# A graph layer with eight experts on one core: second expert layer with slots as rows, weight splitting on VectorE alone

**Profile.** How to read it: one execution, slowest core, us unless ns; L and a number is a source line. 1 busy time by engine, 2 the same in 40 slices (tenths; PEclk the granted TensorE clock), 3 DMA queues, 4 the chain that set the end, 5 groups by cost and what they waited for, 6 DMA issues and landing times.

```text
span 707.6 us, 14040 instructions
## 1 busy us (share of the span) xinstructions
PE 629.3 (89%) x4512; PEld 561.5 (79%) x4512; DVE 549.3 (78%) x1245; ACT 336.4 (48%) x718; POOL 161.2 (23%) x182
## 2 busy tenths in 40 slices
PE   2999999999999999953378999999999999999993
PEld 2877777877867777741258899999999999999992
DVE  4499999999655656549877959798897979798851
ACT  1522111111254333323016758686886968586841
POOL 4500000000000000010013404445361625345341
PEclk9699999999999999975558999999999999999997
DMA  8900000000001111043043564957667695949511
GB/s 228 262 3 1 0 0 0 0 0 0 2 7 52 49 38 58 29 161 134 0 153 118 195 233 124 306 201 238 228 223 243 206 304 178 309 150 278 181 23 22
DMA packets 43934, 87.37 MB, mean 123 GB/s; under 512 B 2509, under 2 KB 2672, under 8 KB 43907
## 3 DMA queue, kind: packets, MB, share of 16 engines
q1 hardware_dynamic: 40367, 80.80, 34.3%
q0 software_dynamic: 3072, 6.13, 4.2%
q10 hardware_dynamic: 468, 0.10, 0.1%
HBM read 78.85 MB, written 8.18 MB: 123 GB/s over the span
## 4 chain that ended last, share of the span: by engine, by line
PE 55%; DVE 24%; issue 10%; DVEq 3%; ACT 3%; DMA 1%; POOL 1%; SPq 0%; ACTq 0%; POOLq 0%
PE bank L795 17%; PE bank L796 12%; PE bank L667 6%; PE bank L578 5%; PE bank L550 3%; DVE pre L1537 3%; DVE parts L1499 3%; DVE hid L1512 3%; PE bank L526 2%; DVEq L1161 2%; PE bank L598 2%; PE bank L593 2%; DMA raw_qk<-in_L_mix_W_qkv_dram 1%; DVE key1h L1142 1%; DVE slot1h L1483 1%
## 5 line engine op out<-in xcount | busy, mean ns | idle before, releaser
L1014 ACT ACTIVATE parts<-raw 128x512 fp32r<-128x512 f32 x256 | 142.3, 618 | 32.6 <-PE bank L796 30.3
L795 PE MATMUL bank<-xgT,parts 128*128 128x376 f32 x512 | 151.5, 339 | 3.2 <-DVE pre L1537 1.8
L795 PE MATMUL bank<-hid,parts 128*128 128x376 f32 x512 | 152.0, 338 | 1.4 <-DVE pre L1537 1.4
L796 PE MATMUL bank<-xgT,parts 128*128 128x256 f32 x512 | 143.9, 281 | 0.0
L796 PE MATMUL bank<-hid,parts 128*128 128x256 f32 x512 | 143.9, 281 | 0.0
L1499 DVE TENSOR_TENSOR parts<-raw,parts 128x512 fp32r<-128x512 f32 x192 | 122.8, 681 | 24.2 <-ACT parts L1014 23.0
L795 PEld LDWEIGHTS bank<-xgT,parts 128*128 128x128 f32 x512 | 97.2, 190 | 4.1 <-DVE pre L1537 2.3
L795 PEld LDWEIGHTS bank<-hid,parts 128*128 128x128 f32 x512 | 96.2, 188 | 3.7 <-DVE pre L1537 3.2
L796 PEld LDWEIGHTS bank<-xgT,parts 128*128 128x128 f32 x512 | 98.6, 193 | 0.0
L796 PEld LDWEIGHTS bank<-hid,parts 128*128 128x128 f32 x512 | 96.7, 189 | 0.0
L468 POOL TENSOR_TENSOR parts<-raw,parts 128x512 fp32r<-128x512 f32 x32 | 41.3, 1291 | 179.0 <-ACT parts L1014 179.0
(11 more groups left out here) (245 smaller groups left out, 924.6 us busy)
## 6 DMA issues: line engine op xcount, KB each, us to landing
raw<-in_L_ffn_w_dram SPq DMA_DIRECT2D x64, 1024.0 KB, 5.9
out_dram<-X SPq DMA_DIRECT2D x10, 250.0 KB
xn_rows<-xn_t SPq DMA_DIRECT2D x10, 250.0 KB
X<-in_x_dram SPq DMA_DIRECT2D x1, 2240.0 KB
raw_qk<-in_L_mix_W_qkv_dram SPq DMA_DIRECT2D x1, 2048.0 KB, 9.2
raw_g<-in_L_gnn_W_dram SPq DMA_DIRECT2D x1, 1024.0 KB, 18.5
Wv<-in_L_mix_W_qkv_dram SPq DMA_DIRECT2D x1, 1024.0 KB, 21.7
Wo<-in_L_mix_W_out_dram SPq DMA_DIRECT2D x1, 1024.0 KB, 21.7
```

Source lines behind the costliest of these rows:

```text
L795: mm(ps[:, 0:2 * SLOTS], parts[:, slot, 0, row, cols], moving, start=start, stop=False, skip_group_check=True)
L796: return mm(ps[:, 0:WIDE], parts[:, slot, 1, row, cols], moving[:, 0:WIDE], start=False, stop=stop, skip_group_check=True)
L1014: av(parts[:, c % WR, 0, j, :], raw[:, c % WR, j, :], ACT.Copy).then_inc(w_hi_ready, 1)
```

**Starting point.**

| what | value |
|---|---|
| time, median of 3 runs | 709.06 us (708.28 to 711.69) |
| the profiled execution: its time, its span | 709.33 us, 707.6 us |
| busy over the span: PE, VectorE, ScalarE, GpSimd | 89%, 78%, 48%, 23% |
| 560 to 600 us (experts), 40 us: PE, VectorE, ScalarE, GpSimd busy | 39.77, 34.88, 30.66, 18.45 us |
| granted clock of TensorE from 400 to 680 us | 1.00 (2.4 GHz) |
| L1499, VectorE, low weight rows 128x512: number, mean | 192, 681 ns |
| L468 and L470, GpSimd, low weight rows 128x512: number, mean | 32 each, 1291 and 1608 ns |
| L1512, VectorE, low part of two hidden rows 128x376: number, mean | 64, 1123 ns |

**Reference program.**

```python
xn = _layernorm(x, axis=-1)
x = x + gnn(xn, edge_index, edge_weight, W, alpha) + mix(xn, W_qkv, random_matrix, W_out, b_out)
x = x + ffn(_layernorm(x))

def ffn(xf):
    probs = softmax(xf @ gate_w.T + gate_b)
    ...                                     # top 2 experts per node; per expert its best `cap` nodes
    xg = xf[sel_idx]
    h = gelu(einsum('ecd,edh->ech', xg, w1) + b1[:, None, :])
    out = einsum('ech,ehd->ecd', h, w2) + b2[:, None, :]
    weighted = out * sel_w[..., None]
    return zeros((T, D)).at[sel_idx.reshape(-1)].add(weighted.reshape(-1, D))
```

**Patch.** The second layer is turned around: the hidden slots are the stationary operand and the weights move, 512 columns at a time, so the result has slots as rows. The low parts of 128 slots go in a product of their own, those of the other 60 share one with their high parts, in the upper half of the partitions. `yT`, `y_cross` and the transposes `turn_out` are gone; VectorE adds the bias (loaded for each expert, spread over the partitions) and the halves in `sum_y`, ScalarE scales both blocks in `weigh_y`. The first layer's products go round four banks instead of three. All low weight rows are made by VectorE, three rows for each piece of the first layer and five for each of the second. The split of the next expert's gathered rows (`x_hi`, `x_lo`) moves to the head of the last piece. In mixing, the transposes of the normalised rows come after the aggregation's second half, and `attend` comes ahead of `gate`.

```diff
+            def slot_product(q, slot, row):
+                w_hi, w_lo = parts[:, slot, 0, row, :], parts[:, slot, 1, row, :]
+                first_hi, rest, first_lo = hid[:, q, 0:SB], hid[:, q, SB:2 * SB], hid[:, q, 2 * SB:]
+                begins, ends = q == 0, q == HT - 1
+                mm(PY[0][:], first_hi, w_hi, start=begins, stop=False)
+                mm(PY[0][:], first_hi, w_lo, start=False, stop=False)
+                mm(PY[0][:], first_lo, w_hi, start=False, stop=ends)
+                mm(PY[1][:], rest, w_hi, start=begins, stop=False)
+                return mm(PY[1][:], rest, w_lo, start=False, stop=ends)
...
                             q = CH * (c - NCH) + j
-                            for d in range(KD):
-                                last = split_product(PO[d], c % WR, j, d, hid[:, q, :], q == 0, q == HT - 1)
+                            last = slot_product(q, c % WR, j)
...
-                    if c == 0 and not first:
-                        turn_out(e - 1)
...
             def hid_lo(e, q):
                 dve.wait_ge(hid_hi_ready, e * (HT // 2) + (q // 2 + 1))
-                v.tensor_tensor(hid[:, q:q + 2, SLOTS:], gel[:, q % 4:q % 4 + 2, :], hid[:, q:q + 2, 0:SLOTS].bitcast(F32),
+                two = slice(q % 4, q % 4 + 2)
+                v.tensor_tensor(hid[:, q:q + 2, 2 * SB:], gel[:, two, 0:SB], hid[:, q:q + 2, 0:SB].bitcast(F32), ALU.subtract)
+                v.tensor_tensor(hid[:, q:q + 2, ROWS:ROWS + SLOTS - SB], gel[:, two, SB:], hid[:, q:q + 2, SB:SLOTS].bitcast(F32),
                                 ALU.subtract).then_inc(hid_lo_ready, 1)
...
+            def sum_y(e, n):
+                if n == 0:
+                    dve.wait_ge(piece_out, e * NCH + 2 * NCH)
+                    dve.wait_ge(b2_in, e * 16 + 16)
+                    dve.wait_ge(y_free, e + 1)
+                    v.tensor_tensor(y[:, 0, :], PY[0][:], b2_all[:], ALU.add).then_inc(y_summed, 1)
+                elif n == 1:
+                    v.tensor_tensor(y_low[:], PY[1][HALF:P, :], b2_all[HALF:P, :], ALU.add).then_inc(y_low_ready, 1)
+                else:
+                    dve.wait_ge(y_low_ready, e + 1)
+                    v.tensor_tensor(y[0:HALF, 1, :], PY[1][0:HALF, :], y_low[:], ALU.add).then_inc(y_summed, 1)
...
                         if c < NCH and j > 0:
-                            split_lo(e, c + LEAD, j - 1, CH - 2)
-                        if c >= NCH and (not last_one or c + LEAD < NP):
-                            split_lo(e + (c + LEAD) // NP, (c + LEAD) % NP, j, CH)
+                            split_rows(e, (c * FEW + j - 1,), last_one)
+                        if c >= NCH:
+                            at = NCH * FEW + (c - NCH) * MANY + j
+                            split_rows(e, (at, at + 1) if j == CH - 1 else (at,), last_one)
...
             for e in range(NE):                      # GpSimd
-                for c in range(NCH):
-                    split_end(e * NP + c + LEAD)
...
                 aggregate(t, 0)                      # mixing, TensorE
-                turn_xn2(t - 1)
                 if not last_one:
                     spread(t + 1)
                 aggregate(t, 1)
+                turn_xn2(t - 1)
+                attend(t)
                 pe.wait_ge(xn2T_ready, t)
                 gate(t - 1)
-                attend(t)
```

More of the change, by code:

```diff
@@ L84, in gps_layer @@
     SLOTS = 188
-    SB = 96
+    SB, HALF = P, P // 2
     BLOCKS = (slice(0, SB), slice(SB, SLOTS))
-    ROWS = 2 * SB
+    ROWS = SB + HALF
     FILLED = (SB, CAP - SB)
@@ L97, in gps_layer @@
     EARLY, LATE = LEAD + 1, 2
-    assert SLOTS >= CAP and CH == KD and WR == NCH
+    FEW, MANY = CH - 1, CH + 1
+    assert ROWS >= SLOTS >= CAP and CH == KD and WR == NCH
     xn2_rows = nc.dram_tensor("xn2_rows", (N, D), F32, kind="Internal").ap()
@@ L118, in gps_layer @@
         b1T = keep("b1T", [P, NE * HT])
-        b2T = keep("b2T", [P, NE * KD])
         gwT = keep("gwT", [P, KD, NE])
@@ L207, in gps_layer @@
         b1_row = first("b1_row", [NE * HT, P])
-        b2_row = first("b2_row", [NE * KD, P])
         second = Region(nc, late)
@@ L258, in gps_layer @@
         xgT = em("xgT", [P, KD, 2 * SLOTS], F32R)
-        yT = em("yT", [P, KD, SLOTS])
-        y_cross = em("y_cross", [P, KD, SLOTS])
         y = em("y", [SB, 2, D])
+        y_low = em("y_low", [HALF, D])
+        b2_all = em("b2_all", [P, D])
         pre = em("pre", [P, 4, SLOTS])
@@ L264, in gps_layer @@
         em = Region(nc, wcat_at)
-        hid = em("hid", [P, HT, 2 * SLOTS], F32R)
+        hid = em("hid", [P, HT, 2 * ROWS], F32R)
         gel = em("gel", [P, 4, SLOTS])
@@ L272, in gps_layer @@
         slot1h = em("slot1h", [TP, 2, T, ROWS], BF16)
-        slot_map = em("slot_map", [VALS, 2, ROWS])
+        slot_map = em("slot_map", [VALS, 2, 2 * SB])
         rows_zeroed = sem("rows_zeroed"); edges_in = sem("edges_in"); x_in = sem("x_in")
@@ L305, in gps_layer @@
         raw_in = [sem(f"raw_in{i}") for i in range(WR)]
-        w_hi_ready = sem("w_hi_ready"); w_lo_ready = sem("w_lo_ready"); w_end_ready = sem("w_end_ready"); piece_out = sem("piece_out")
+        w_hi_ready = sem("w_hi_ready"); w_lo_ready = sem("w_lo_ready"); piece_out = sem("piece_out")
         first_gathered = sem("first_gathered")
@@ L309, in gps_layer @@
         hid_out = sem("hid_out"); pre_ready = sem("pre_ready"); hid_hi_ready = sem("hid_hi_ready")
-        hid_lo_ready = sem("hid_lo_ready"); gelu_done = sem("gelu_done"); y_cross_ready = sem("y_cross_ready"); yT_ready = sem("yT_ready")
-        y_out = sem("y_out"); y_ready = sem("y_ready"); y_stored = sem("y_stored")
+        hid_lo_ready = sem("hid_lo_ready"); gelu_done = sem("gelu_done"); b2_in = sem("b2_in"); y_low_ready = sem("y_low_ready"); y_summed = sem("y_summed")
+        y_ready = sem("y_ready"); y_stored = sem("y_stored")
         EDGE_STEPS, EXP_AT, GEN_STEPS = 8, 2, 9
@@ L365, in expert @@
                         sp.wait_ge(w_lo_ready, e * NP + (c + LEAD + 1))
-                        sp.wait_ge(w_end_ready, e * NP + (c + LEAD + 1))
                         load_piece(e + ahead // NP, ahead % NP)
@@ L374, in _ @@
                 sp.wait_ge(w_lo_ready, c + 1)
-                sp.wait_ge(w_end_ready, c + 1)
                 load_piece(0, WR + c)
@@ L439, in _ @@
             g.memset(xg[:], 0.0)
+            g.memset(slot_map[:], 0.0)
+            for at in (SLOTS, ROWS + HALF - (ROWS - SLOTS)):
+                g.memset(hid[:, :, at:at + ROWS - SLOTS].bitcast(F32), 0.0)
             g.iota(vals[:, :, :, 0], [[0, T], [0, NE]], base=0, channel_multiplier=1, allow_small_or_imprecise_dtypes=True)
@@ L459, in add_rows @@
             def add_rows(e):
-                pool.wait_ge(y_ready, 2 * e + 4)
+                pool.wait_ge(y_ready, 2 * e + 2)
                 for c, n in enumerate(FILLED):
@@ L463, in add_rows @@
                                          in_=y[0:n, c, :], in_offset=None, compute_op=ALU.add).then_inc(y_stored, 16)
[L465 to L471, removed]
             pool.wait_ge(xn2_stored, 16 * T)
@@ L534, in _ @@
                 last.then_inc(pe_setup, 1)
-            pe.wait_ge(small_in, 80)
+            pe.wait_ge(small_in, 64)
             ps = begin(S_SMALL)
             tr(ps[:, 0:NE * HT], b1_row[:], ident[:])
-            tr(ps[:, 128:128 + NE * KD], b2_row[:], ident[0:NE * KD, 0:NE * KD])
             for k in range(KD):
@@ L767, in _ @@
                 slot_join(e, bank[6])
-            PH, PX, PO = (bank[0], bank[1], bank[4]), (bank[2], bank[3]), (*bank[5:8], bank[4])
+            PH, PX, PY = (bank[0], bank[1], bank[4], bank[7]), (bank[2], bank[3]), (bank[5], bank[6])
             WIDE = max(SLOTS, 256)
@@ L782, in turn_in @@
                     last.then_inc(xgT_out, 1)
-            def turn_out(e):
-                pe.wait_ge(yT_ready, e + 1)
-                for c in range(2):
-                    for d in range(KD):
-                        last = tr(PX[c][0:BLOCKS[c].stop - BLOCKS[c].start, d * P:(d + 1) * P], yT[:, d, BLOCKS[c]], ident[:])
-                    last.then_inc(y_out, 1)
             def split_product(ps, slot, row, col, moving, start, stop):
@@ L801, in expert @@
                     pe.wait_ge(w_lo_ready, e * NP + (c + 1))
-                    pe.wait_ge(w_end_ready, e * NP + (c + 1))
                     if c == 0:
@@ L806, in expert @@
                     if c == NP - 1 and not last_one:
-                        pe.wait_ge(y_ready, e * 2 + 2)
                         if first:
@@ L815, in expert @@
                             pe.wait_ge(pre_ready, e * HT + (q + 1))
-                            if q == 2 and not first:
-                                pe.wait_ge(yT_ready, e)
                             for k in range(KD):
-                                last = split_product(PH[q % 3], c % WR, k, j, xgT[:, k, :], k == 0, k == KD - 1)
```

(81 more changed lines are left out.)

**After the run.** Change in run time: +4.7%.

| what | after |
|---|---|
| time, median of 4 runs | 743.96 us (743.21 to 744.73); the kernel before beside it 708.93 us |
| ratio to before | 1.0471, 95% interval 1.044 to 1.0502: slower |
| the profiled execution: its time, its span | 744.59 us, 742.9 us |
| busy over the span: PE, VectorE, ScalarE, GpSimd | 86%, 74%, 45%, 11% |
| L1474, VectorE, low weight rows: number, mean | 256, 681 ns |

The account below looks back on a forecast made before the run. The prediction took TensorE to bound the expert stage, at 39.15 us per expert. From 709 us it took 5 for the experts, 2 for the end and 2.5 for mixing, giving about 699 us, range 690 to 707.

Parts of the forecast that it names:

- The experts are bound by TensorE, 39.15 us each, so the gain is a sum over TensorE's products: Expert stage: TensorE is always busy at full clock; 0.6 to 0.9 us gained per expert, 5 us in all.
- The end gets about 2 us shorter: End of the kernel: no copy, transposes and second copy, about 2 us gained.
- 512 columns take about 0.235 us, so the second layer gains nothing: Second layer: 80 products of 512 columns take 18.8 us instead of 18.6; no gain, or 0.4 us.
- The eight transposes of the result disappear, 6 us in all: Experts, on TensorE: 0.87 us saved for each of seven experts inside the stream, about 6 us.
- VectorE, with all the low weight rows, is the danger, but without GpSimd's splits it gets back about 4 us an expert: Experts: 8 more weight splits on VectorE; faster hidden-row subtractions give back about 4 us if GpSimd had disturbed them.
- about 36 of 38 were forecast: Experts: VectorE needs about 36 us of a 38 us period, in the first layer about 20 against TensorE's 18.6.
- The strongest way to slower: Experts: hidden-row subtraction stays at 1.1 us, VectorE needs about 40.5 us per expert; about 717 us; slower overall given 0.07.
- Mixing returns 2 to 3 us: Mixing: turning rows after the aggregation's second half returns 2 to 3 us of TensorE's 7.7 us wait.
- 5 were forecast: Eight experts together: 5 us gained in all.
- 0.6 to 0.9: Experts: 0.6 to 0.9 us gained per expert.
- 2.5 us were to be gained ahead of them: Mixing, ahead of the experts: the 2 to 3 us returned there, entered in the sum as 2.5 us.

Follow-up runs that it names:

- 89: The kernel before the change, with the second gather and second add of an expert taking 89 rows instead of 91: 831.29 us, ratio 1.1709.

**Why the prediction was wrong.**

The forecast was 699 us (690 to 707) and faster; it is 743.96 us. The main cause is the row count of the second indirect transfer of each expert. Cutting the 187 slots as 128 and 59 instead of 96 and 91 made it 59, a prime number, and the rows of such a transfer go out one after the other, by all signs on a single DMA engine, where weight loads wait for them. With the gather at 64 rows and the add at 56, and nothing else changed, the kernel took 708.23 us, 35.7 us less; the add has about 30 us of it, the gather about 6.

The Trainium skill, on the page "DMA: Bandwidth & Descriptors", section "Why a DMA increments its semaphore by 16 and not by 1", says that a DMA is split over the largest number of engines up to 16 that divides its slowest dimension, with 127 partitions on one engine as an example. The traces agree for these indirect transfers: the longest landing of the add was 6.9, 10.4, 14.1 and 21.5 us with 56, 57, 58 and 59 rows, and the packet counts fit 14, 3, 2 and 1 engines.

Step by step:

- **The experts are bound by TensorE, 39.15 us each, so the gain is a sum over TensorE's products.** This is the step that failed. It held for the kernel before, but the forecast took over, at no cost, that the weight loads and the indirect DMAs would be on time as before, and it never looked at the row counts of the indirect transfers. After the change, weight loads held up behind the 59 rows landed in 10.2 us (median) where 5.9 was usual; ScalarE waited 62.6 us for them from 400 to 700 us, and six periods took 17.7 us more.
- **The end gets about 2 us shorter.** It got 9.1 us longer, since the 59 rows of the last add went out one by one in 11.2 us. With 56 rows the end is 12.6 us for 13.5 before: the gain by the shorter chain is 0.9 us, not 2.
- **512 columns take about 0.235 us, so the second layer gains nothing.** Right: in the kernel with 64 and 56 rows the products follow each other every 0.234 us, 80 in 18.7 us for 18.6 before.
- **The eight transposes of the result disappear, 6 us in all.** They did, but the transposes of the gathered rows became slower, which the forecast left out: 1.78 us an expert instead of 0.62. They alternate between 128 and 60 rows, before between 96 and 92. With 96 rows in place of 60 the kernel gained 7.65 us. The page "TensorEngine Tiling (Array Packing)" of the Trainium skill says in its section "Key Properties" that a change of the tiling mode drains TensorE, and in its section "Available Configurations" it lists modes with 64 rows beside the one with 128. The two timelines, 1.78 against 0.73 us, are as that would have it, but that the mode is what costs was not shown apart from the row count.
- **VectorE, with all the low weight rows, is the danger, but without GpSimd's splits it gets back about 4 us an expert.** Right in size. The subtraction for two hidden rows takes 415 + 275 ns in two parts, before it took 1123 ns on average: 8 times 0.43 us, 3.5 us an expert. In the run with both repairs VectorE was busy 36.5 of 40 us, which makes 34.6 us of a period of 37.93 where about 36 of 38 were forecast, and TensorE all 40, with no first layer over 18.34 us after the first expert. That GpSimd's splits were what slowed the subtraction fits the trace before: of its 64, the 10 that lay less than a quarter under such a split took 0.53 to 0.54 us, the 47 that lay more than half under one 1.1 to 1.6 us. No run takes the splits away alone. The strongest way to slower that was named, VectorE setting the pace at about 717 us, did not happen; the kernel became slower by another way.
- **Mixing returns 2 to 3 us.** About right for the stage itself: from the first product of the aggregation to the last of the gate it took 118.1 us for 121.95, and 118.1 to 119.5 us in the six profiles of the changed code. TensorE's wait for the rows to be turned fell from 7.7 us to 2.5.
- **Not foreseen, not explained:** TensorE's first transposes start at 15.9 to 16.9 us in all profiles of the changed code with whatever row count (13.4 and 13.8 us in the two of the old code), and aggregation starts at 196.8 to 200.0 us instead of 193.7 and 194.9, which eats most or all of the gain in mixing. What delays that start was not tried.

With both repairs (64 rows in the gather, 56 in the add, 96 in the transposes) the kernel takes 700.58 us, so 43.4 us came from two shapes that the diff changes in passing. It is partly luck that 700.58 lies within 2 us of the forecast of 699, since errors cancel. By the traces the eight experts gained 9.3 us where 5 were forecast, 1.2 us a period and not 0.6 to 0.9; the end gained 0.8 us and not 2; and the experts began 2.1 us later, where 2.5 us were to be gained ahead of them. Three of the 59 rows are not added in that run, so the repair of the add is not a finished kernel; a full one needs another cut of the 187 rows.

**What to carry to other kernels.**

When a block size changes, recompute every transfer that is as long as the block. Of the counts tried, the primes 59 and 89 were the worst: the longest landing of 59 rows was three times that of 56, and the loads on other queues paid too. A slow transfer costs the steady stream nothing as long as the loads keep their lead, as with 57 and 58 rows, and much as soon as they lose it. Check in the same way which operations on TensorE get a small block beside a full one, here 60 rows beside 128. A sum over the bounding engine holds only as long as its suppliers keep their pace.

**What the runs showed of the hardware beyond that.**

- One row more can cost 24 us: 714.19 us with 58 rows in the add, 737.88 us with 59.
- While the DMA engines' mean busy share was 1 or 2 tenths (511 to 513 us in the changed kernel), a 1 MB load waited for its last packets. A mean over 16 engines can hide one that holds everything up.
- The rows of the 59-row add followed each other every 0.25 us beside the weight loads and every 0.158 us with nothing beside them.
- GpSimd itself takes longer to issue such a transfer: 2.91 us for the add of 59 rows, 1.46 us for one of 56 (both at the second add of an expert), and GpSimd's queue had 13,440 packets with 59 rows in both transfers against 2,816 with 64 and 56, nearly all of the extra ones of 8 bytes.
